# Layer norm + Mamba-2 + expert feed-forward on one core: the beginning laid out anew, one product moved to ScalarE

**Trace summary.** How to read it: one execution, slowest core, us unless ns; L and a number is a source line. 1 busy time by engine, 2 the same in 40 slices (tenths; PEclk the granted TensorE clock), 3 DMA queues, 4 the chain that set the end, 5 groups by cost and what they waited for, 6 DMA issues and landing times.

```text
span 1648.6 us, 29073 instructions
## 1 busy us (share of the span) xinstructions
PE 1617.4 (98%) x9720; PEld 1359.1 (82%) x9720; DVE 1407.0 (85%) x2384; ACT 1092.3 (66%) x2967; POOL 693.6 (42%) x433
## 2 busy tenths in 40 slices
PE   7999999999999999999899999999999999999989
PEld 5888888888888888888788888888888888888876
DVE  6888888889898888888888888888989888888886
ACT  5577666666667676666567766766666666676661
POOL 3354434444344344344334443443544434434440
PEclk9999999999999999999999999999999999999999
DMA  4355445444454454453125544544444444445421
GB/s 142 122 149 146 121 137 147 126 133 135 130 140 136 125 145 120 140 146 116 50 79 170 145 130 130 152 126 134 139 127 139 127 132 143 125 137 144 111 71 51
DMA packets 101556, 210.92 MB, mean 128 GB/s; under 512 B 13600, under 2 KB 30624, under 8 KB 101280
## 3 DMA queue, kind: packets, MB, share of 16 engines
q1 hardware_dynamic: 101408, 209.06, 43.8%
HBM read 205.87 MB, written 3.15 MB: 127 GB/s over the span
## 4 chain that ended last, share of the span: by engine, by line
PE 91%; DVE 5%; issue 2%; ACT 1%; POOL 1%; DMA 0%; SPq 0%; DVEq 0%; POOLq 0%; ACTq 0%
PE bank_a L971 21%; PE bank_c L971 20%; PE bank_d L1099 7%; PE acc L1123 7%; PE acc L1125 7%; PE acc L1124 7%; PE bank_b L1108 5%; PE bank_c L980 4%; PE bank_b L1088 3%; PE acc L971 3%; PE bank_c L1088 2%; PE bank_b L971 1%; DVE fall L799 1%; PE bank_d L1133 1%; DVE state L789 1%
## 5 line engine op out<-in xcount | busy, mean ns | idle before, releaser
L367 POOL TENSOR_TENSOR wlo<-wraw,whi 128x1024 fp32r<-128x1024 f32 x128 | 304.6, 2380 | 774.5 <-PE bank_a L971 750.2
L799 DVE TENSOR_TENSOR_SCAN fall<-fade_row,ident 128x512 f32<-128x512 f32 x256 | 313.3, 1225 | 1.0 <-POOL m_t L342 1.0
L747 DVE SCALAR_TENSOR_TENSOR u<-bank_a,par,u 128x511 f32<-128x511 f32 (+2 forms) x384 | 285.1, 743 | 5.6 <-ACT u L529 5.4
L789 DVE SCALAR_TENSOR_TENSOR state<-state,chunk_decay,bank_b 128x64 f32<-128x64 f32 x512 | 121.0, 278 | 167.9 <-PE bank_b L1088 163.2
L538 ACT ACTIVATE x_dt<-bank_c,dt_tok 128x64 f32<-128x64 f32 x992 | 220.5, 377 | 0.0
L971 PE MATMUL bank_a<-xhi,whi 128*128 128x512 f32 x544 | 213.6, 393 | 0.8 <-POOL wlo L351 0.4
L538 ACT ACTIVATE x_dec<-bank_c,decay 128x64 f32<-128x64 f32 x744 | 165.6, 322 | 72.8 <-PE bank_c L980 72.8
L1123 PE MATMUL acc<-wo_split,y_split 128*128 128x512 f32 x512 | 212.0, 414 | 0.0
L971 PE MATMUL bank_a<-xhi,wlo 128*128 128x512 f32 x544 | 211.8, 389 | 0.0
L971 PE MATMUL bank_a<-xlo,whi 128*128 128x512 f32 x544 | 211.7, 389 | 0.0
L971 PE MATMUL bank_c<-xhi,whi 128*128 128x512 f32 x512 | 202.1, 395 | 0.0
(11 more groups left out here) (240 smaller groups left out, 3248.9 us busy)
## 6 DMA issues: line engine op xcount, KB each, us to landing
wraw<-in_wmain_dram SPq DMA_DIRECT2D x128, 512.0 KB, 4.3
fade_row<-fade_scratch SPq DMA_DIRECT2D x256, 256.0 KB, 4.3
woraw<-in_wo_dram SPq DMA_DIRECT2D x128, 256.0 KB, 3.2
sdo<-exp_acs_scratch SPq DMA_DIRECT2D x256, 96.0 KB, 4.2
wraw<-in_wbc_dram SPq DMA_DIRECT2D x16, 512.0 KB, 3.6
out_dram<-xacc SPq DMA_DIRECT2D x8, 256.0 KB, 2.0
xacc<-in_x_dram SPq DMA_DIRECT2D x4, 256.0 KB, 3.7
xacc<-in_x_dram SPq DMA_DIRECT2D x1, 1024.0 KB, 7.8
```

The lines of the kernel that those rows point to most:

```text
L367: v.tensor_tensor(wlo[:, tp.q].rearrange("p a k c -> p (a k c)"), wraw[:, tp.q, :], whi[:, tp.q].rearrange("p a k c -> p (a k c)").bitcast ...
L747: v.scalar_tensor_tensor(out=u[:, lag:T], in0=bank_a[:, 0:T - lag], scalar=hp[:, TAP3 - lag:TAP3 - lag + 1], in1=u[:, lag:T], op0=ALU.mult ...
L799: v.tensor_tensor_scan(fall[:, i], fade_row[:, ta.q, i], ident4[:], 0.0, ALU.mult, ALU.add)\
```

**Timings so far.**

| what | before |
|---|---|
| time, median of 3 runs | 1652.01 us (1651.88 to 1652.06) |
| the profiled execution: its time, its span | 1650.32 us, 1648.6 us |
| TensorE busy, share of the span | 1617.4 us, 98% |
| VectorE, ScalarE, GpSimd busy | 1407.0, 1092.3, 693.6 us |
| share of TensorE in the chain that ended last | 91% |
| constants ready for TensorE (last select on GpSimd ends) | at 3.17 us |
| rstd of the first layer norm ready (GpSimd) | at 9.79 us |
| one pass of xhi (ScalarE), of xlo (VectorE) | 0.60 us, 0.69 us |
| wdt_lo (VectorE, L633) | 9.34 to 10.02 us |
| one pass of wlo (GpSimd, L351) | 2.40 us |
| one pass of whi (ScalarE, L453) | 1.06 us |
| DMA from 0 to 13.5 us | 3.7 MB, about 0.33 MB per us once running |

**Task.**

```python
x = x + mamba2(layernorm(x), in_proj_w, conv_w, conv_b, dt_bias, A_log, D, norm_weight, out_proj_w)
x = x + ffn(layernorm(x), W_base, b_base, W_router, A, B)     # top 2 of 8 low-rank experts
# x: 2 x 512 x 512; in mamba2:
proj = hidden_states @ in_proj_w.T
gate, hBC, dt = jnp.split(proj, [INTER, INTER + CONV_DIM], axis=-1)   # 8192, 8192 + 2048, 128
hBC = silu(conv4(hBC) + conv_b)
hs, Bx, Cx = jnp.split(hBC, [INTER, INTER + G * N], axis=-1)
A = -jnp.exp(A_log)
dt = jax.nn.softplus(dt + dt_bias)
A_dt = A * dt              # its cumulative sums in chunks of 128 give the decays
...                        # scan over chunks, gate, grouped RMS norm, output projection
```

**Patch.**

- The loads are issued in another order: the four x tiles, head and the dt weights, then B/C weights 0, and only then bcpar, par, the second batch row, and B/C weights 1.
- VectorE normalises the four tiles first and makes the constants (a_neg, wdt_lo) after them.
- ScalarE rounds B/C weights 0 ahead of the four xhi passes; GpSimd waits with the first two wlo passes until the fourth tile is normalised.
- TensorE runs four fp32 matmuls (ones with the identity, 512 columns, result not used) as soon as the constants are there, and waits for the dt weights only at the dt projection.
- dt times the decay rate is an activation with a scale on ScalarE and no longer a pass of VectorE.

```diff
@@ sync
-            sp.dma_start(par[:], par_d).then_inc(s["consts_in"], 16)
-            sp.dma_start(bcpar[:], bcpar_d).then_inc(s["consts_in"], 16)
-            sp.dma_start(head[:], head_d).then_inc(s["consts_in"], 16)
-            sp.dma_start(wdt_raw, wdt_d).then_inc(s["consts_in"], 16)
-            sp.dma_start(xacc[:, 1], x_d[1].rearrange("t p d -> p t d")).then_inc(s["x_in1"], 16)
+            sp.dma_start(head[:], head_d).then_inc(s["head_in"], 16)
+            sp.dma_start(wdt_raw, wdt_d).then_inc(s["head_in"], 16)
...
                     sp.dma_start(wraw[:, j % 2, :], wbc_d[gp]).then_inc(s[f"bc_in{j % 2}"], 16)
+                    if b == 0 and j == -1:
+                        sp.dma_start(bcpar[:], bcpar_d).then_inc(s["consts_in"], 16)
+                        sp.dma_start(par[:], par_d).then_inc(s["consts_in"], 16)
+                        sp.dma_start(xacc[:, 1], x_d[1].rearrange("t p d -> p t d")).then_inc(s["x_in1"], 16)
@@ gpsimd, split_bc
                         pool.wait_ge(s["bc_hi"], b * NG + (gp + 1))
+                        if b == 0 and g is None:
+                            pool.wait_ge(s["ln_xn"], NT)
@@ scalar
-            act.wait_ge(s["consts_in"], 64)
+            act.wait_ge(s["head_in"], 32)
...
+            round_bc(0, 0, 0)
             for t in range(NT):
                 x_high(0, t)
...
                 def dt_tables():
 
+                    act.wait_ge(s["dt_v"], b * 10 + 9)
+                    v.activation(a_t[:], dt_t[:], ACT.Copy, scale=a_neg[:, 0:1]).then_inc(s["dt_a"], 1)
                     act.wait_ge(s["dt_tr"], b * 2 + 1)
...
-                    if gp is not None and not (b and j < 0):
+                    if gp is not None and not (b and j < 0 or j == -2):
                         round_bc(b, gp, half)
@@ vector
             def constants():
-                dve.wait_ge(s["consts_in"], 64)
                 dve.wait_ge(s["wdt_ready"], 2)
...
             norm_scale(0)
-            constants()
             for t in range(NT):
                 normalise(0, 0, t)
+            constants()
...
                 chain(v.tensor_tensor(dt_t[:], ln, pos, ALU.add), 9)
-                v.tensor_scalar(a_t[:], dt_t[:], a_neg[:, 0:1], None, ALU.mult).then_inc(s["dt_v"], 1)
@@ tensor
             pe.wait_ge(s["consts_ready"], 1)
-            pe.wait_ge(s["wdt_ready"], 4)
+            for _ in range(4):
+                v.matmul(bank_d[:], ones[:], ident4[:], start=True, stop=True)
...
             def project_dt(m):
 
+                pe.wait_ge(s["wdt_ready"], 4)
...
-                    pe.wait_ge(s["dt_v"], b * 11 + 10)
+                    pe.wait_ge(s["dt_a"], b + 1)
                     transposes(a_t[:], acc[0]).then_inc(s["dt_tr"], 1)
```

More of the change, by code:

```diff
@@ L154, in preln_mamba2_moe_kernel @@
         s = {k: sem(k) for k in (
-            "consts_in consts_pool consts_ready wdt_ready "
+            "head_in consts_in consts_pool consts_ready wdt_ready "
             "x_tile0 x_tile1 x_tile2 x_tile3 x_in1 "
             "ln_stats ln_agg ln_var ln_rstd ln_xn ln_tr ln_hi ln_lo "
-            "dt_pe dt_v dt_act dt_tr dt_tables dt_sums dt_done half_tanh fade_done "
+            "dt_pe dt_v dt_a dt_act dt_tr dt_tables dt_sums dt_done half_tanh fade_done "
             "bc_in0 bc_in1 bc_hi bc_lo bc_pe bc_u0 bc_conv bc_silu bc_tr bc_g bc_b_done bc_g_done "
@@ L460, in softplus @@
                 def softplus():
-                    act.wait_ge(s["dt_v"], b * 11 + 2)
+                    act.wait_ge(s["dt_v"], b * 10 + 2)
                     v.activation(fall[:, 0], a_t[:], ACT.Exp).then_inc(s["dt_act"], 1)
-                    act.wait_ge(s["dt_v"], b * 11 + 4)
+                    act.wait_ge(s["dt_v"], b * 10 + 4)
                     v.activation(x_dt[:].rearrange("p c l -> p (c l)"), fall[:, 1], ACT.Ln).then_inc(s["dt_act"], 1)
                 def dt_tables():
+                    act.wait_ge(s["dt_v"], b * 10 + 9)
+                    v.activation(a_t[:], dt_t[:], ACT.Copy, scale=a_neg[:, 0:1]).then_inc(s["dt_a"], 1)
                     act.wait_ge(s["dt_tr"], b * 2 + 1)
@@ L484, in bc @@
                         softplus()
+                    if b == 0 and j == 0:
+                        act.wait_ge(s["consts_in"], 32)
                     if g is not None:
@@ L564, in step @@
                             act.wait_ge(s["dt_tables"], b * 2 + 2)
-                            act.wait_ge(s["dt_v"], b * 11 + 11)
+                            act.wait_ge(s["dt_v"], b * 10 + 10)
                         done(act, "tr_pe", tx.i)
@@ L704, in chain @@
                     ins.then_inc(s["dt_v"], 1)
-                    dve.wait_ge(s["dt_v"], b * 11 + k)
+                    dve.wait_ge(s["dt_v"], b * 10 + k)
                 z, up, ln = fall[:, 0], fall[:, 1], x_dt[:].rearrange("p c l -> p (c l)")
@@ L1025, in dt_transposes @@
                 def dt_transposes():
-                    pe.wait_ge(s["dt_v"], b * 11 + 9)
+                    pe.wait_ge(s["dt_v"], b * 10 + 9)
                     transposes(dt_t[:], acc[1]).then_inc(s["dt_tr"], 1)
-                    pe.wait_ge(s["dt_v"], b * 11 + 10)
+                    pe.wait_ge(s["dt_a"], b + 1)
                     transposes(a_t[:], acc[0]).then_inc(s["dt_tr"], 1)
@@ L1051, in bc @@
                             if j == 0 and k == 1:
-                                pe.wait_ge(s["dt_v"], b * 11 + 1)
+                                pe.wait_ge(s["dt_v"], b * 10 + 1)
                             project(bank, lambda kc: whi[:, j % 2, k, kc, :],
```

**Predicted.** TensorE was taken to bound the kernel, 98% of the span. Gains of 2.2 us at the start and 1.8 us in batch row 1 sum to 4.0, giving 1648.0; 1648.3 us was forecast, allowing for handovers, range 1647.2 to 1650.9.

**Effect.** About level: a run takes 0.29% less time than it did.

The changed kernel takes 1646.87 us (median of 9 runs, 1645.16 to 1650.02), the kernel before 1652.06 us beside it (9 runs, 1649.12 to 1653.82). The ratio is 0.9971, with a 95% interval of 0.9961 to 0.9981, so 3.1 to 6.4 us of 1652 are gained. The profiled executions differ by 4.0 us: spans 1648.6 and 1644.6 us.

The account below looks back on a forecast made before the run.

Parts of the forecast that it names:

- TensorE wakes before its work comes: At the start: dummy matmuls from about 3.2 us leave TensorE quick; last xhi stands near 13.0 us instead of 14.8.
- wlo, the rest part of the B/C weights, off the path: At the start: GpSimd's first wlo is done at 14.9; B/C projection starts near 16.1 instead of 18.28, 2.2 us gained.
- The product of dt and the decay rate on ScalarE: Batch row 1: product takes 0.6 us on ScalarE, ready as dt transposes end; TensorE's 1.83 us wait goes, 1.8 us gained.
- The rival, given one chance in three: Start: GpSimd's wlo first, wdt_lo ends at 14.8, B/C projection starts at 18.6; 1650.5 us with row 1's gain; one in three.
- The term that was too small: At the start, layer norm: normalising starts at 9.85 us instead of 9.94 and ends near 11.8.
- losses in later handovers: After the gains: a little may be lost in later handovers, so 1648.3 us was said instead of 1648.0.

**Why the prediction was right, and where one term was too small.**

The change made the kernel faster for the two reasons that were forecast, and in nearly their sizes: the first B/C projection is done 2.39 us earlier, of which 2.28 us are left at the dt projection of batch row 1, and a wait of TensorE of 1.83 us for one small product in batch row 1 is gone, which brings 1.73 us. Together that is the 4.0 us by which the profiled spans differ, 1648.6 and 1644.6 us.

- **TensorE wakes before its work comes.** The forecast had the last xhi end near 13.0 us since the transposes would run at full pace: it ended at 13.07, the 16 transposes took 2.03 us for 3.55. With the waking matmuls taken out of the changed kernel the transposes took 3.65 us, and from the first normalise pass to the first B/C projection it was 8.13 us for 6.48. That 1.65 us is the largest piece of the start, and it needs the rest of the change beside it: all the reordering without the waking gained 0.2 us (8.34 to 8.13), and the waking without the reordering 0.1 us (8.25). The Trainium skill, "TensorE: Matmul & The Clock Gate", section "What's actually happening", says that the throttled state is the default and that activity lifts it; the traces agree, with 3.55 us for 16 transposes (0.89 us for four) when TensorE comes from idleness and 0.44 us for four later.
- **wlo, the rest part of the B/C weights, off the path.** Forecast: GpSimd has it ready at 14.9, before the dt projection ends. It was ready at 14.55; the B/C projection followed the dt projection with no gap, at 16.20, forecast 16.1. Its own matmuls also took 2.72 us and not 3.03, since TensorE didn't stand idle ahead of them (3.01 to 3.04 us in the five traces where it did, 2.72 to 2.73 in the three where it didn't); the forecast hadn't counted these 0.3 us. With waking and the new order of VectorE's work but the old order of loads, B/C weights 0 landed at 13.6 and not 9.8, and the projection stood at 17.20: the loads in order of need, together with ScalarE's rounding of these weights ahead of xhi, are worth about 1.1 us.
- **The product of dt and the decay rate on ScalarE.** Forecast: 1.8 us in batch row 1, nothing in row 0. The transposes behind it start 0.75 us after those of dt in the changed kernel and 0.76 us in a kernel with this part alone, for 2.49 us before: 1.7 us. The cause named was right too: VectorE's pass, which reads and writes only SBUF, took 2.45 us because a GpSimd pass of 2.42 us had started 0.25 us before it; in batch row 0 of the kernel before, with GpSimd idle, the same pass of VectorE took 0.49 us, and ScalarE's took 0.72 us beside the same pass of GpSimd (0.6 was forecast).
- **The rival, given one chance in three: GpSimd's wlo pass starts first and holds up wdt_lo, VectorE's pass for the rest part of the dt weights.** It did not come: wdt_lo began at 11.61, GpSimd's wlo at 11.78, and wdt_lo took 0.68 us. The margin was 0.17 us, the same 0.17 us in the changed kernel without its waking matmuls (11.27 and 11.44), although its first pass came 0.35 us earlier; so it looks to belong to the program and not to one execution, as both passes are released by the fourth normalise pass. GpSimd then paid: its first wlo pass took 2.77 us for 2.40. The danger was real: with GpSimd let go one tile earlier, wdt_lo took 2.78 us, and the way from the first normalise pass to the B/C projection was 1.84 us longer; forecast for this case was 2.5 us. The Trainium skill, "SBUF — State Buffer", section "Who interferes with whom", says that the order of issue and not the shape of the operation decides who blocks whom; the traces agree, with 0.68 us for wdt_lo when it is ahead of GpSimd and 2.78 us when it is behind.
- **The term that was too small: normalising starts at 9.85 instead of 9.94.** The forecast took 0.1 us for freeing the layer norm of its wait for the dt weights, from one trace in which the work on them happened to end as rstd (the last statistic of the layer norm) was ready. In the kernel with the product alone moved, VectorE started 1.16 us after rstd (8.92, 10.08), and in the one with waking alone 1.68 us after it (9.32, 11.00). In the changed kernel it starts 0.03 us after rstd (9.69, 9.72). In the four traces in which VectorE makes the constants first, the first normalise pass starts 1.5 us after the dt weights reach ScalarE, whenever that is. So this part is worth 0.1 to 1.7 us, by when the load arrives, and it also keeps the waking from being lost: with waking alone TensorE idled 2.14 us and its transposes ran at a granted clock of 0.50. The measured time, 1646.87 us, lies 1.4 us below the 1648.3 that was forecast. Of that, 0.3 us were allowed for losses in later handovers, and none came: from the second transposes of batch row 1 to the end it is 827.63 us before and 827.64 after. For the other 1.1 us, falls of the granted clock are not the reason: in timed executions with a mean granted clock of 1.00 the changed kernel took 1645.16 to 1646.30 us (4 of its 9, median 1645.9) and the kernel before 1649.53 to 1652.87 (25 of 32, median 1650.9), 5.0 us apart where the traces have 4.0. That the late dt weights make this difference fits the scatter of these executions, 3.3 us for the kernel before and 1.1 us for the changed one, and 0.7 us (4 executions) with waking and late constants alone; but the timed executions have no traces and those of the changed kernel are few, so it is likely and not shown.

What the medians of the timed runs can't do is to tell the parts apart. The product alone gave a ratio of 0.9994 (0.9984 to 1.0003), waking with late constants the same. The sizes above are read from traces, in place, most of them from one execution each.

**What to carry to other kernels.**

A waking run of TensorE pays only if what follows comes soon: take every load that the first real work doesn't need out of its way, on each engine's queue and in the order of the loads. Where VectorE and GpSimd both work from SBUF, look at which one starts first in the stretch that the critical path crosses; a small pass of VectorE that had started behind a long one of GpSimd lasted here until the long one ended (2.45 us for 0.49), and on ScalarE the same product took 0.72 us beside it. For a gain of 0.1% read the stretch from a fixed event in the trace, since one early load or one late fall of the clock moves the whole span by as much.

**What the runs showed of the hardware that was not expected.**

- **The granted clock in the profile is not to be trusted before TensorE has worked.** In the kernel before, over 9.9 to 14.2 us, the transposes went at half their later pace (0.89 us for four, later 0.44), and the column of the granted clock, the last but two, reads 1.00:

```profile
9.90:14.20 4.30, 3.55 (x16) 3.28 (x16) 3.44 (x8) 1.79 (x3) 0.00 (x0) 1.00 0.70 278
```

  When it had been waked and then idled 2.14 us, the transposes went at the same slow pace (3.55 us for 16), and the column read 0.50. The two levels are 1.2 and 2.4 GHz; for the start the durations have to be read.
- **A short idle time does or doesn't cool TensorE, at the same length.** After its waking it idled 1.32 and 1.70 us and stayed at full speed, and 2.14 us and fell to 0.50. With GpSimd let go earlier it idled 2.10 us ahead of the dt projection and stayed at 1.00. In the last tiles every one of these kernels idles 1.48 us once, and in three of eight profiled executions the granted clock fell to 0.50 in it or right behind it, for some 3 to 4 us; the stretch from batch row 1's transposes to the end was then 828.8 to 829.4 us, and 827.4 to 827.6 in the others. What decides it isn't shown here. The changed kernel doesn't escape this: its mean granted clock was below 1.00 in 5 of 9 timed executions (1646.87 to 1650.02 us, for 1645.16 to 1646.30 in the others), that of the kernel before in 7 of 32, and that of the kernel with only the product moved in 8 of 10.
- **The waking takes hold at different times.** The waking matmuls begin at 3.2 us in every kernel that has them. Their weight loads take 0.34 us while TensorE is slow and 0.19 us when it is quick, and the first quick one stands at 6.67, 7.33, 7.54 and 8.44 us in four executions. In the fifth, the one with GpSimd let go earlier, all of them were slow, the last at 8.51 us, and yet the transposes from 9.57 us on were quick (1.96 us for 16). So four matmuls were enough in the three executions where no more than 1.70 us of idle time followed them, but with little to spare.
- **VectorE's passes that read one input from PSUM were not held up.** In the changed kernel the four xlo passes, which read the transposes' result there, ran from 12.21 to 14.69 us (2.48 us, 0.62 each) right through GpSimd's wlo pass, which had started at 11.78.
- **The same loads land at different times.** The x tiles, loaded first in every kernel, led to rstd at 8.86 to 9.79 us in eight executions, and the dt weights, the eighth load in the old order, reached ScalarE at 8.16 to 9.50 us in its five executions.
